# Gate logits and a counting product moved within the end of the second layer

## The edit

Before, the routes of batches 0, 1 and 2 and the count stand ahead of pv of batch 3. After, only route 0 stands there; route 1 stands between otr and oT of batch 3, route 2 after its gate, and the count after route 3. Banks of on-chip result memory are handed out in the order of the list, so the steps from there on take other banks of the same ring of four.

```diff
         if b + 2 < B:
             o += groups("kprobs", 1, b + 2)[:6]
         else:
-            o += [("route", i) for i in range(B - 1) if b == B - 1] + [("count",)] * (b == B - 1)
+            o += [("route", 0)] * (b == B - 1)
         o += pv(b)
         if b + 2 < B:
             o += groups("kprobs", 1, b + 2)[6:]
     last = sum(out(B - 1), [])
-    o += [("wfirst", 0, 0), ("otr", 1, B - 1, 0), ("otr", 1, B - 1, 1), ("wsplit", 0, 0), last[0], ("wfirst", 0, 1)] + last[1:]
-    o += [("wfirst", 1, 0), ("wsplit", 0, 1), ("route", B - 1)] + [("ytok", i) for i in range(B)] + [("xtok", i) for i in range(B)]
+    o += [("wfirst", 0, 0), ("otr", 1, B - 1, 0), ("otr", 1, B - 1, 1), ("wsplit", 0, 0), ("route", 1), last[0], ("wfirst", 0, 1)] + last[1:] + [("route", 2)]
+    o += [("wfirst", 1, 0), ("wsplit", 0, 1), ("route", B - 1), ("count",)] + [("ytok", i) for i in range(B)] + [("xtok", i) for i in range(B)]
```

## The program it belongs to

```python
# second layer, attention
u = solve_triangular(A, v, lower=True)
o = einsum('bhij,bhjd->bihd', softmax(causal(sc)), u)      # the attention product
x = x + o @ Wo
# second layer, mixture of experts; xt is the gated x, 1024 tokens
scores = softmax(xt @ wg)                                  # wg: 256 x 8, the gate logits
gate_vals, idx = top_k(scores, 2)
loc = cumsum(one_hot(idx[:, s])) - 1 + counts              # place of a token in its expert
disp = disp.at[idx[:, s], pos].add(xt * valid)             # 256 places for each expert
h = gelu(einsum('ecd,edh->ech', disp, fc1_w) + fc1_b)
eo = einsum('ech,ehd->ecd', h, fc2_w) + fc2_b              # scattered back, times the gate values
```

## Where the time went without the edit

| | before |
|---|---|
| median of 3 runs | 781.09 us |
| profiled execution, its own time | 783.57 us |
| span of its trace | 781.8 us |
| TensorE (PE) busy | 512.3 us, 66% |
| VectorE (DVE) busy | 566.9 us, 73% |
| ScalarE (ACT) busy | 329.5 us, 42% |
| GpSimd (POOL) busy | 214.1 us, 27% |
| mean granted TensorE clock | 0.774 of full speed |

### Profiler output for the unedited kernel

How to read it: one execution, slowest core, us unless ns; L and a number is a source line. 1 busy time by engine, 2 the same in 40 slices (tenths; PEclk the granted TensorE clock), 3 DMA queues, 4 the chain that set the end, 5 groups by cost and what they waited for, 6 DMA issues and landing times.

```text
span 781.8 us, 17527 instructions
## 1 busy us (share of the span) xinstructions
PE 512.3 (66%) x7117; PEld 416.5 (53%) x7117; DVE 566.9 (73%) x1184; ACT 329.5 (42%) x779; POOL 214.1 (27%) x313
## 2 busy tenths in 40 slices
PE   0451754895595853444647577758887873799995
PEld 0341643784485742332435355536654653799995
DVE  6899599797859994678676877666475446768861
ACT  4335243453355622006365611433411343368771
POOL 3000000000000000000685881880683001325443
PEclk9965656896798977665667676659898856699999
DMA  8055005032000020175007133002202238256622
GB/s 310 22 118 122 0 18 105 1 85 38 1 2 1 1 55 0 49 156 122 4 3 158 13 75 61 7 5 49 64 10 63 31 143 283 88 153 204 191 29 27
DMA packets 48209, 56.02 MB, mean 72 GB/s; under 512 B 25136, under 2 KB 42048, under 8 KB 43648
## 3 DMA queue, kind: packets, MB, share of 16 engines
q1 hardware_dynamic: 44784, 49.90, 24.7%
q0 software_dynamic: 3344, 4.99, 3.4%
HBM read 43.15 MB, written 10.49 MB: 69 GB/s over the span
## 4 chain that ended last, share of the span: by engine, by line
PE 37%; DVE 27%; issue 8%; ACT 4%; DMA 1%; POOL 1%; SPq 0%; POOLq 0%; DVEq 0%; ACTq 0%
PE psum L904 32%; DVE arena L1705 3%; PE psum L1138 3%; DVE arena L1687 2%; DVE arena L1856 2%; ACT psum L1408 1%; DVE arena L1692 1%; DVE arena L1695 1%; DVE arena L1693 1%; DVE arena L1853 1%; DVE arena L1590 1%; DVE arena L1618 1%; DVE arena L1634 1%; DVE psum L1654 1%; DVE arena L1655 1%
## 5 line engine op out<-in xcount | busy, mean ns | idle before, releaser
L904 PE MATMUL psum<-arena 32*32 32x16 f32 (+20 forms) x5281 | 354.6, 278 | 192.1 <-DVE arena L1634 76.6
L904 PEld LDWEIGHTS psum<-arena 98*32 98x32 bf16 (+8 forms) x5281 | 273.6, 128 | 269.7 <-DVE arena L1634 79.3
L2086 POOL TENSOR_TENSOR arena<-arena 128x31 f32<-128x31 f32 (+15 forms) x124 | 69.0, 556 | 9.7
L1705 DVE TENSOR_REDUCE arena<-psum 128x4 f32<-128x1024 f32 (+2 forms) x80 | 59.7, 789 | 11.6 <-PE psum L904 11.1
L1373 ACT ACTIVATE arena<-psum 128x512 f32<-128x512 f32 (+1 forms) x80 | 50.5, 687 | 40.0 <-PE psum L904 40.0
L2084 POOL TENSOR_TENSOR arena<-arena 128x31 f32<-128x31 f32 (+15 forms) x124 | 64.4, 520 | 9.7
L1408 ACT ACTIVATE psum<-psum,arena 128x256 f32<-128x256 f32 (+7 forms) x128 | 45.3, 367 | 27.8 <-DVE arena L1695 27.5
L1604 DVE TENSOR_TENSOR_SCAN arena<-arena 128x255 f32<-128x255 f32 x64 | 42.5, 727 | 11.4 <-ACT arena L1318 11.3
L2065 POOL DMA_DIRECT2D arena<-wq x1 | 0.9, 862 | 171.9 <-PE psum L904 171.9
L1318 ACT ACTIVATE arena<-arena 128x255 f32<-128x255 f32 x64 | 27.2, 498 | 46.4 <-DVE arena L1590 46.4
L2110 POOL DMA_INDIRECT out<-arena x16 | 31.2, 1948 | 48.9 <-DVE arena L2010 46.8
(11 more groups left out here) (185 smaller groups left out, 890.4 us busy)
## 6 DMA issues: line engine op xcount, KB each, us to landing
arena<-fc SPq DMA_DIRECT2D x16, 1024.0 KB, 5.0
arena<-parts SPq DMA_DIRECT2D x40, 256.0 KB, 4.6
parts<-arena SPq DMA_DIRECT2D x16, 384.0 KB, 3.6
arena<-parts SPq DMA_DIRECT2D x40, 128.0 KB, 5.5
arena<-arena SPq DMA_DIRECT2D x128, 8.0 KB
arena<-xT SPq DMA_DIRECT2D x1, 1024.0 KB, 10.4
arena<-w1T SPq DMA_DIRECT2D x1, 1024.0 KB, 10.8
arena<-w2T SPq DMA_DIRECT2D x1, 1024.0 KB, 13.0
```

The costliest lines, as they stand in the source:

```text
L904: return nc.tensor.matmul(out, lhsT, rhs, start=start, stop=stop)
L1705: ins = V.tensor_reduce(mneg[:, at + first:at + end], src, axis=AX.X, op=ALU.max, negate=True)
L2086: ins = G_.tensor_tensor(X3[:, k + 1:BLK, 0:w], X3[:, k + 1:BLK, 0:w], tmp, ALU.add)
```

## Forecast, written ahead of the run

The prediction took the kernel as one chain across the engines where the change acts, with TensorE in strict program order and bounding what follows. 1.7 - 0.83 - 0.25 = 0.6 us gained, forecast 780.5 us, range 777.8 to 782.3.

## On the chip

The edit hardly moved the run time (-0.36%).

The changed kernel takes 776.66 us (median of 22 runs, 773.6 to 781.39) and the kernel before, run beside it, 779.31 us (22 runs). The ratio is 0.9964 with a 95% interval of 0.9947 to 0.9982: 2.8 us faster, between 1.4 and 4.1. A second comparison, on another occasion, gave 0.9955 [0.9924, 0.9987].

The account below looks back on a forecast made before the run.

Parts of the forecast that it names:

- The start of the attention product: Attention product of batch 3: waits for transfers of solved values, so starts 1.7 us sooner instead of 4.1.
- The rival: Large weight transfer behind the small ones delays their landing; attention product still near 625.6 us, total 782.5; no separate chance.
- The moved logits of batch 1: In a TensorE gap of 1.05 us they take 1.88, so the transposes behind them come 0.83 us later.
- The moved logits of batch 2 and the count: Logits fit the 2.23 us gate gap, their VectorE steps (0.35 us) have slack; count costs 0.25 us before the transposes.
- What follows is bound by TensorE and moves along: Behind the moved steps: the rest, bound by TensorE, shifts with the 0.6 us gain.

## Looking back

### Why the prediction was wrong

Forecast was 780.5 us in a range of 777.8 to 782.3, a gain of 0.6 us; measured was 776.66, a gain of 2.8 us (1.4 to 4.1) on a kernel before that itself came out at 779.31 and not at 781.09. So 1.8 us of the miss is the start from which the forecast was reckoned, and the rest, about 2 us, is gain that it had left out.

The traces show two causes of the gain. The attention product of batch 3 started 1.7 to 2.0 us sooner, which was forecast. And TensorE's clock, which fell to half ahead of the output projection before, now held through it: the projection took 2.01 us instead of 3.79. This was not forecast. All traces, in us from T0, the first TensorE product behind the last wait of the last solve of batch 3; "rank results" are what VectorE needs to place the tokens in their experts:

| kernel | attention product starts | projection takes | projection read | rank results read | end |
|---|---|---|---|---|---|
| before, first trace | 6.51 | 3.79 | 20.02 | 30.75 | 162.7 |
| before, second trace | one piece with the work ahead | 3.79 | 20.01 | 30.76 | 162.6 |
| changed, as much TensorE work ahead as before | one piece with the work ahead | 3.79 | 19.96 | 30.83 | 162.8 |
| changed, first trace | 4.81 | 2.01 | 15.33 | 26.59 | 156.8 |
| changed, second trace | 4.49 | 2.01 | 16.17 | 28.19 | 159.2 |
| changed, logits of batch 1 back ahead | 4.48 | 2.01 | 15.54 | 25.80 | 157.3 |
| changed, nothing in the gaps | 5.16 | 2.01 | 16.78 | 26.64 | 156.9 |
| changed, held back by a wait | 6.89 | 2.01 | 18.11 | 28.37 | 159.9 |

**The start of the attention product: right.** The logits of two batches and a count were taken from ahead of it. They were priced at 4.1 us of TensorE and took 3.6 (6.51 - 2.92, the work ahead before and after), which changed nothing, as only 1.7 us were forecast to be won, because the solved values arrive by transfers. The product started 1.70 us sooner in one trace (4.81 against 6.51) and 2.02 in the other (4.49), behind a wait. In the first trace the transfers' last issue ended at 593.97 + 25.33 = 619.30 us, and the product followed 1.31 us later (1.31 to 1.33 in four traces in which it waited for them); 1.33 had been taken over from batch 2. Timeline of SyncE's queue, kernel after:

```profile
593.97 25.33 SPq L866 DMA_DIRECT2D arena<-arena  x32
619.40 1.01 SPq L791 DMA_DIRECT2D arena<-fc  x2
```

The rival was that the large weight transfers issued right behind (the second row) would hold up the landing. They were issued there, and the lag stayed at 1.31 us: it is refuted.

**The moved logits of batch 1: mis-sized.** They were priced at 1.88 us in a gap of 1.05, a delay of 0.83. The 1.88 was read where the clock was at half. In the gap the clock was full (0.97 to 1.00 at T0 + 11 to 14 us in all eight traces), they took 0.96 us, and TensorE still idled 0.25 us behind them: no delay.

**The moved logits of batch 2 and the count: right at the low clock, too cheap at the full one.** They were priced at 0.25 us, with slack for their VectorE steps. With the same work put back ahead of the attention product, and so the low clock of before, the stretch from reading the projection to reading the rank results took 30.83 - 19.96 = 10.87 us against 10.73 in the kernel before: 0.14 us. In the changed kernel it takes 26.59 - 15.33 = 11.26 us, and 12.02 in its second trace. In the first this is the clock, which fell at about T0 + 18 us: the 32 transposes of output and residual took 6.25 us at a lower clock instead of 5.52. The kernel before, then the changed kernel:

```profile
643.16 5.52 PE psum L1181 x32
635.01 6.25 PE psum L1181 x32
```

In the second trace TensorE began the transposes at full clock, and then the slack was gone: they waited 1.03 us for VectorE to read the last logits. So 0.5 to 1.3 us of the gain are given back here against the kernel before.

**"What follows is bound by TensorE and moves along": this step failed, and it is the main cause of the missed size.** What follows didn't move along, it became faster, because TensorE's clock held through the projection. The forecast had no term for the clock. In all three traces with the long work ahead of the attention product the clock fell again between 14 and 15 us behind T0, and the projection took 3.79 us; in all five with less work it was full in the projection, 2.01 us. From the start of the attention product to reading the projection that is 13.51 us before, 10.52 and 11.68 in the changed kernel: 3.0 and 1.8 us won. From the rank results to the end it is 132.0 us before and 130.2 and 131.1 after: 1.8 and 0.9 us more, of which the first 24 products of expert 0 show 1.0 in the first trace (5.50 to 4.49 us). That this part is the clock too is read from the windows only: from expert 0's first product on, the mean clock of 16.5 us was 0.71 before and 0.81 in the first trace of the changed kernel. The sum for the first trace: 1.7 + 3.0 - 0.5 + 1.8 = 6.0 us, against 162.7 - 156.8 = 5.9. For the second: 2.0 + 1.8 - 1.3 + 0.9 = 3.4, against 3.5.

That it is TensorE's long work ahead, and not the filled gaps or the earlier start, is shown by two controls, one trace each. With the same work put back ahead and everything else changed, the clock fell again and the part behind T0 took 162.8 us, all of the gain gone. With a wait of 4.01 us in place of that work, the attention product started even later than before (T0 + 6.89), and yet the clock held, the projection took 2.01 us, and the part behind T0 took 159.9 us. In both the clock came back at T0 + 11 us, and in the 3 us behind that TensorE was as busy in one as in the other (stretch, length, busy with instructions, clock, share of the transfer engines, GB/s; work put back, then wait):

```profile
630.87:633.87 3.00, 2.23 (x28) 0.97 0.53 216
628.72:631.72 3.00, 2.25 (x30) 0.98 0.72 306
```

Then it fell at T0 + 14.6 us in the first and held until T0 + 21 us in the second. Chance is left little room by all eight traces, three with the long work and five without it, which fall on the two sides without an exception. These are verdicts of the traces. Timed, the kernel with the work put back took 779.33 us beside 780.37 for the kernel before and 778.3 for the changed one, which doesn't tell it from either; the kernel with the wait took 0.999 [0.9962, 1.0017] of the kernel before, an interval that holds both 162.7 - 159.9 = 2.8 us less and no gain at all.

The Trainium skill, "TensorE: Matmul & The Clock Gate", section "What's actually happening", says that "the default state is throttled, and activity releases the throttle". The return to full clock agrees: in the kernel before, it came at T0 + 11 us, behind 10 us in which TensorE was busy throughout. By that rule more work ahead should help the clock and idle time should hurt it. For the second fall the traces show the other direction: TensorE was busy 7.00 of the 7.00 us behind T0 in the kernel before and lost the clock again, and it was the kernel with 2.98 us busy in that stretch that kept it through the projection. The measurement decides for this kernel.

What stays open: the profiles are one execution each and show 5.9 and 3.5 us behind T0, the timed comparisons 2.8 and 3.5; at which instants the clock was full in the other timed executions isn't recorded. Their mean granted clocks are, and they lean the same way: 0.777 on average for the kernel before (33 executions) beside 0.781 for the changed one (10) and 0.778 with the work put back (12), and on the second occasion 0.776 before (23) beside 0.782 with the wait (12). When the clock first comes back also varies within one program, about 8 us behind T0 in one trace of the changed kernel and about 10 in the other. And which property of the work ahead (its length, its lack of breaks, its kind) brings the second fall was not separated further.

### What to carry to other kernels

Steps in front of a product that waits for a transfer cost only what they reach beyond the landing; find the landing from an earlier batch, as the 1.3 us from the last issue to the product were found here. Price a moved step at the clock of the place to which it goes, not of the place from which its row comes: the same eight products took 1.88 and 0.96 us. And where the granted clock changes near the edit, carry a case in which the steps behind it run at the other level, with its own chance; here it was worth 4.3 and 1.4 us in the two traces of the changed kernel (3.0 - 0.5 + 1.8 and 1.8 - 1.3 + 0.9, with what the moved steps gave back taken off), beside 1.7 and 2.0 for the earlier start.

### What the runs showed of the hardware

In all eight traces the clock fell to half within 2 us behind T0, while TensorE was fully busy, but behind a stretch in which it had mostly idled. It returned to full at T0 + 8 us in the first trace of the changed kernel, behind 3 us of uninterrupted work, and at T0 + 11 in the kernel before, behind 10 us of it. The second fall came behind part idle stretches too (1.58 of 3.00 us busy in the kernel before, 0.49 of the last 2.00 in the first trace of the changed kernel), but how soon it came depended on the work much further back. TensorE alone, columns as above; the 2 us ahead of T0 and the 7 us behind it, the kernel before:

```profile
617.08:619.08 2.00, 0.31 (x16) 1.00 0.13 16
619.08:626.08 7.00, 7.00 (x57) 0.55 0.42 105
```

The kernel in which a wait replaced the work:

```profile
617.72:624.72 7.00, 2.98 (x36) 0.56 0.33 84
```

Both have half clock for most of this stretch, and they differ only later: 0.50 and 1.00 at T0 + 15 to 18 us. So the effect of work on the clock came some 8 us behind that work, on steps that the edit doesn't touch.
